# A chunked scan with all decay products on VectorE and a new order of work on four engines

**Profiler page.** The page is one execution under the profiler, slowest core; times in us unless marked ns, Lnnn a source line. Parts: engine busy times, 40 slices in busy tenths (PEclk is TensorE's granted clock), DMA queues, the critical chain, the costliest instruction groups (busy, mean ns, idle before and its releaser), DMA issues. The chain is left out here.

```text
span 394.2 us, 11448 instructions
## 1 busy us (share of the span) xinstructions
PE 342.0 (87%) x5008; PEld 193.9 (49%) x5008; DVE 254.7 (65%) x506; ACT 198.9 (50%) x329; POOL 93.9 (24%) x99
## 2 busy tenths in 40 slices
PE   3469987999799998999999988999799988987773
PEld 1134654565544754465644754465544754545430
DVE  3744676658557786668457786668647785637534
ACT  1033554475536655474536655474636654483531
POOL 2400244003420234003420234003520234002500
PEclk9759996999879998999779998999879996999855
DMA  8852215110260225111260225111330225020202
GB/s 280 187 133 72 58 37 117 46 34 5 58 161 14 78 57 121 43 35 57 58 162 13 79 57 117 46 33 59 77 90 13 78 55 111 2 59 33 58 0 106
DMA packets 21265, 28.58 MB, mean 72 GB/s; under 512 B 15328, under 2 KB 15328, under 8 KB 21216
## 3 DMA queue, kind: packets, MB, share of 16 engines
q1 hardware_dynamic: 21216, 27.86, 26.9%
HBM read 8.19 MB, written 4.19 MB: 31 GB/s over the span
## 5 line engine op out<-in xcount | busy, mean ns | idle before, releaser
L1079 PE MATMUL ba<-gmat,xdt 64*32 64x64 f32 x2048 | 46.9, 237 | 13.7 <-DVE gmat L587 11.0
L1079 PEld LDWEIGHTS ba<-gmat,xdt 64*32 64x32 f32 x2048 | 34.5, 116 | 40.5 <-issue 24.8
L334 POOL TENSOR_TENSOR gs<-gs,mhalf 128x1 f32<-128x1 f32 x16 | 8.8, 548 | 133.6 <-DVE gs L407 133.6
L348 POOL TENSOR_TENSOR xdt<-xbt,g_dt 128x256 f32<-128x256 f32 x32 | 22.1, 716 | 74.9 <-DVE xd L556 74.9
L958 PE MATMUL fa<-uu,conv_w 128*128 128x512 f32 x64 | 34.1, 614 | 0.0
L959 PE MATMUL fa<-uu,conv_w 128*128 128x512 f32 x64 | 32.6, 591 | 0.0
L587 DVE TENSOR_TENSOR gmat<-bb,cbs 128x512 f32<-128x512 f32 x32 | 21.3, 686 | 17.1 <-ACT bb L795 16.9
L769 ACT ACTIVATE xbc<-fa,wgt 128x512 f32<-128x512 f32 x32 | 21.7, 679 | 13.2 <-PE fa L959 13.2
L362 POOL TENSOR_TENSOR gmat<-gmat,cbs 128x512 f32<-128x512 f32 x16 | 20.3, 1267 | 32.1 <-ACT gmat L795 32.1
L339 POOL TENSOR_TENSOR x<-x_in,x 128x1024 f32<-128x1024 f32 x7 | 16.5, 2360 | 39.3 <-DVE x L468 39.3
L764 ACT ACTIVATE zs<-fa 128x512 f32<-128x512 f32 x16 | 9.6, 597 | 29.0 <-PE fa L948 29.0
(11 more groups left out here) (144 smaller groups left out, 751.9 us busy)
## 6 DMA issues: line engine op xcount, KB each, us to landing
uu<-u SPq DMA_DIRECT2D x32, 256.0 KB, 4.0
x_in<-in_x SPq DMA_DIRECT2D x8, 512.0 KB, 5.4
ystack<-mlp SPq DMA_DIRECT2D x16, 256.0 KB, 3.9
out<-res SPq DMA_DIRECT2D x8, 512.0 KB, 3.1
rrow<-in_rrows SPq DMA_DIRECT2D x4, 512.0 KB, 8.9
ct<-xbc SPq DMA_DIRECT2D x16, 128.0 KB, 2.3
wgt<-in_weight SPq DMA_DIRECT2D x1, 803.5 KB, 6.3
cst<-in_const SPq DMA_DIRECT2D x1, 520.0 KB, 4.5
```

Source lines behind the costliest of these rows:

```text
L348: nc.gpsimd.tensor_tensor(xdt[:, b, :, :, at:at + HDIM], turned_x(b)[:, :, odd::2, :], per_head(g_dt[:, :], b)[:, :, odd::2, :], ALU.mult)\
L1079: last = mm(ba[r:r + 2 * HDIM, s, j * SUB:(j + 1) * SUB], xdt[steps, b, i, pair, odd * 2 * HDIM:(odd + 1) * 2 * HDIM], gmat[i][steps, b, 2 ...
```

**Starting point.**

| | before |
|---|---|
| median of 3 runs | 397.27 us |
| profiled execution | 396.02 us, span 394.2 us |
| TensorE busy (PE) | 342.0 us, 87% |
| weight loads (PEld) | 193.9 us, 49% |
| VectorE busy (DVE) | 254.7 us, 65% |
| ScalarE busy (ACT) | 198.9 us, 50% |
| GpSimd busy (POOL) | 93.9 us, 24% |
| mean granted TensorE clock | 0.894 |

**Computes.**

```python
x = x + dct2d(group_norm(x))                 # two products with a 32x32 cosine matrix
u = group_norm(x)                            # as 1024 tokens x 64 channels
z0, x0, z, xBC, dt = split(u @ in_proj_w.T)  # 64, 64, 64, 128, 4 columns
dt = softplus(dt + dt_bias)
xs, B, C = split(silu(causal_conv(xBC, 4 taps) + conv_b))   # 64, 32, 32
# scan over the 1024 tokens, 4 heads of 16 channels, state 32:
h = h * exp(dt * A) + dt * x_t * B_t
y_t = C_t . h
y = (y + D * xs) * silu(z)
y = y * rsqrt(mean(y * y) + eps) * norm_w
out = concat(silu(z0) * x0, y) @ out_proj_w.T
s = sigmoid(relu(mean(out) @ se_w1.T + b1) @ se_w2.T + b2)
return x + out * s
```

**Patch.** All eight products go to VectorE, straight from the four PSUM banks, and GpSimd's `main` is gone. Two of the four banks swap places. The order of the calls changes on VectorE, ScalarE and TensorE; `out_sum` and `state_y` are called for one half at a time; some waits of TensorE move to other calls. The small results of the output gate move from the bank `fsm` to `fa`.

```diff
--- before.py
+++ after.py
@@ -72,12 +72,12 @@
 
 def on_pool(v):
 
-    return v % 4 == 3
+    return v < 0
 
 
 def products(n, v):
 
-    return CHUNKS * 3 // 4 * n + v + 1 - (v + 1) // 4
+    return CHUNKS * n + v + 1
 
 
 def products_pool(n, v):
@@ -162,10 +162,10 @@
         bsm = ps("bsm", [P, HALF])
         ba = ps("ba", [P, 2, HALF])
         bb = ps("bb", [P, 2, HALF])
-        diff_banks = bb[:, 0, :], bb[:, 1, :], bsm[:, :], fa[:, 1, :]
+        diff_banks = bb[:, 0, :], bb[:, 1, :], fa[:, 1, :], bsm[:, :]
         entering = bsm[:, 0:STATE * LINKS].rearrange("p (a k) -> p a k", k=LINKS)
         dt_ps = fsm[:, 128:128 + CHUNKS * SIDE]
-        se1_ps, se2_ps = fsm[0:32, 16:17], fsm[:, 17:18]
+        se1_ps, se2_ps = fa[0:32, 0, 0:1], fa[:, 0, 1:2]
         sums_ps = bsm[:, 0:GCOLS]
         total_ps = fsm[:, 32:32 + SUBS]
         csum_t = bsm[0:GCOLS, 2 * GCOLS:2 * GCOLS + P]
@@ -356,21 +356,12 @@
                 pool.wait_ge(t1_ready, 2 * n + s + 1)
                 nc.gpsimd.tensor_tensor(td[:, cols], td[:, cols], e_ch[:, cols], ALU.add).then_inc(td_ready, 1)
 
-            def main(n, v):
-
-                pool.wait_ge(l_ready, CHUNKS * n + v + 1)
-                nc.gpsimd.tensor_tensor(gmat[v][:, :, :, :], gmat[v][:, :, :, :],
-                                        cbs[:, :, v, :].unsqueeze(2).to_broadcast([P, 2, HEADS, SUB]), ALU.mult)\
-                    .then_inc(gp_ready, 1)
-
             def step(n, p):
                 norm(n + 1, 0)
                 x_dt(n)
                 residual(n + 1, 1 - p)
-                main(n, 3)
                 norm(n + 1, 1)
                 direct_add(n, 0)
-                main(n, 7)
                 direct_add(n, 1)
 
             norm(0, 0)
@@ -383,9 +374,7 @@
             for n in range(1, PAIRS - 1):
                 step(n, n % 2)
             x_dt(PAIRS - 1)
-            main(PAIRS - 1, 3)
             direct_add(PAIRS - 1, 0)
-            main(PAIRS - 1, 7)
             direct_add(PAIRS - 1, 1)
 
         @block.vector
@@ -648,19 +637,19 @@
                 if later(n):
                     y_norm(n - 1, 0)
                 state(n)
+                dct_out(m)
                 if later(n):
                     y_norm(n - 1, 1)
-                dct_out(m)
                 main(n, range(0, 2))
+                state_y(n, 0)
                 if later(n):
                     out_mean(n - 1)
-                state_y(n, 0)
-                main(n, range(2, 3))
+                norm2_stats(m)
+                main(n, range(2, 4))
+                state_y(n, 1)
+                norm_var(m, 1)
                 if later(n):
                     out_relu(n - 1)
-                norm2_stats(m)
-                state_y(n, 1)
-                norm_var(m, 1)
                 main(n, range(4, 5))
                 norm_shift(m, 1)
                 main(n, range(5, 8))
@@ -705,7 +694,7 @@
             main(PAIRS - 1, range(0, 2))
             state_y(PAIRS - 1, 0)
             state_y(PAIRS - 1, 1)
-            main(PAIRS - 1, range(2, 7))
+            main(PAIRS - 1, range(2, 8))
             gated_y(PAIRS - 1, 1, 0)
             out_mean(PAIRS - 2)
             gated_y(PAIRS - 1, 1, 1)
@@ -813,11 +802,10 @@
                 act.wait_ge(yln_ready, 2 * n + s + 1)
                 nc.scalar.activation(ba[:, s, :], ba[:, s, :], ACT.Exp, scale=-0.5).then_inc(yr_ready, 1)
 
-            def out_sum(n):
-                for s in range(2):
-                    act.wait_ge(o_done, 2 * n + s + 1)
-                    nc.scalar.activation(out_of(n)[:, s * HALF:(s + 1) * HALF], out_bank(n, s), ACT.Identity,
-                                         accum_out=osum[:, s:s + 1]).then_inc(o_ready, 1)
+            def out_sum(n, s):
+                act.wait_ge(o_done, 2 * n + s + 1)
+                nc.scalar.activation(out_of(n)[:, s * HALF:(s + 1) * HALF], out_bank(n, s), ACT.Identity,
+                                     accum_out=osum[:, s:s + 1]).then_inc(o_ready, 1)
 
             def out_exp(n):
                 act.wait_ge(se2_done, n + 1)
@@ -835,19 +823,21 @@
                 if later(n):
                     y_rms(n - 1, 0)
                     y_rms(n - 1, 1)
+                direct(n, 1)
                 cb(n)
+                main(n, range(0, 2))
                 decay_exp(n, 0)
-                main(n, range(0, 2))
                 if later(n):
-                    out_sum(n - 1)
+                    out_sum(n - 1, 0)
                 decay_exp(n, 1)
-                main(n, range(2, 4))
+                main(n, range(2, 3))
+                if later(n):
+                    out_sum(n - 1, 1)
+                main(n, range(3, 6))
+                norm2(m)
                 if later(n):
                     out_exp(n - 1)
-                direct(n, 1)
-                main(n, range(4, 5))
-                norm2(m)
-                main(n, range(5, 8))
+                main(n, range(6, 8))
                 gates_exp(m)
                 gates_ln(m)
                 nc.scalar.preload_act_table_set(silu)
@@ -873,20 +863,22 @@
             sums(PAIRS - 1)
             y_rms(PAIRS - 2, 0)
             y_rms(PAIRS - 2, 1)
+            direct(PAIRS - 1, 1)
             cb(PAIRS - 1)
-            direct(PAIRS - 1, 1)
+            main(PAIRS - 1, range(0, 2))
             decay_exp(PAIRS - 1, 0)
-            main(PAIRS - 1, range(0, 2))
             decay_exp(PAIRS - 1, 1)
-            main(PAIRS - 1, range(2, 5))
-            out_sum(PAIRS - 2)
-            main(PAIRS - 1, range(5, 8))
+            out_sum(PAIRS - 2, 0)
+            main(PAIRS - 1, range(2, 6))
+            out_sum(PAIRS - 2, 1)
+            main(PAIRS - 1, range(6, 8))
             y_square(PAIRS - 1, 0)
             y_rms(PAIRS - 1, 0)
             y_square(PAIRS - 1, 1)
             y_rms(PAIRS - 1, 1)
             out_exp(PAIRS - 2)
-            out_sum(PAIRS - 1)
+            out_sum(PAIRS - 1, 0)
+            out_sum(PAIRS - 1, 1)
             out_exp(PAIRS - 1)
 
         @block.tensor
@@ -903,8 +895,6 @@
                 norm(m, 0)
 
             def norm2(m):
-                if later(m):
-                    pe.wait_ge(se_exp, m - 1)
                 norm(m, 1)
 
             def dct1(m):
@@ -931,15 +921,15 @@
             def project_z0(m, s):
                 if s == 0:
                     pe.wait_ge(dct_ready, m + 1)
+                    if later(m):
+                        pe.wait_ge(se_exp, m - 1)
                 elif later(m):
                     pe.wait_ge(g_ready, products(m - 1, 4))
                 mm((fa, bb)[s][:, 0, :], W["z0"], u[:, s * HALF:(s + 1) * HALF], start=True, stop=True).then_inc(z0_done, 1)
 
             def project_x0(m, s):
-                if s == 0:
-                    pe.wait_ge(l_ready, CHUNKS * m)
-                elif later(m):
-                    pe.wait_ge(g_ready, products(m - 1, 5))
+                if later(m):
+                    pe.wait_ge(g_ready, products(m - 1, 6 - s))
                 mm((fa, bb)[s][:, 1, :], W["x0"], u[:, s * HALF:(s + 1) * HALF], start=True, stop=True).then_inc(x0_done, 1)
 
             def project_z(m):
@@ -963,7 +953,7 @@
 
 
                 pe.wait_ge(gate_ready, m + 1)
-                pe.wait_ge(e_ready, 2 * m)
+                pe.wait_ge(l_ready, CHUNKS * m)
                 mm(bsm[:, 0:GCOLS], C["suf"], g_a[:, :], start=True, stop=True)
                 mm(csum_t, g_a[:, :], C["tri"], start=True, stop=True).then_inc(gsum_done, 1)
 
@@ -1011,29 +1001,28 @@
                                   xbt[b][r, k, at:at + STATE], start=True, stop=True)
                 last.then_inc(s_done, 1)
 
-            def state_y(n):
-
-                pe.wait_ge(st_ready, n + 1)
+            def state_y(n, s):
+
+                if s == 0:
+                    pe.wait_ge(st_ready, n + 1)
                 if n == PAIRS - 1:
                     pe.wait_ge(yn_ready, 4 * n)
-                for s in range(2):
-                    if later(n) and n < PAIRS - 1:
-                        pe.wait_ge(o_ready, 2 * n - 1 + s)
-                    for j in range(1 - s, CHUNKS):
-                        q = s * CHUNKS + j
-                        for b in range(2):
-                            for half in range(2):
-                                at = (1 - b) * CH + half * STATE
-                                r = slice(at, at + STATE)
-                                y_at = b * CH + half * STATE
-                                last = mm(ba[y_at:y_at + STATE, s, j * SUB:(j + 1) * SUB], st_t[r, q - 1, :],
-                                          (ct if at == BROW[b] else xbc)[b][r, q * SUB:(q + 1) * SUB], start=True, stop=True)
-                    last.then_inc(yi_done, 1)
+                elif later(n):
+                    pe.wait_ge(o_ready, 2 * n - 1 + s)
+                for j in range(1 - s, CHUNKS):
+                    q = s * CHUNKS + j
+                    for b in range(2):
+                        for half in range(2):
```

(42 more changed lines are left out.)

**After the run.** Change in run time: -6.9%.

The changed kernel takes 370.81 us (median of 4 runs, 368.95 to 372.83), against 397.14 us for the kernel before on the same chip. The ratio is 0.931, with a 95% interval of 0.9213 to 0.9408: about 26 us, or 7%, faster. The profiled execution took 369.18 us, with a span of 367.4 us. Medians are over all runs, while the ratios leave out a run that lies more than 1.5% above the fastest of its kernel.

What follows compares the result with a forecast made beforehand. TensorE was taken to bound each pair's middle. Gains of 1.0, 0.5 and 1.8 us less 0.7 us leave 2.6 us per pair, 18 us in seven pairs: 397 becomes about 380 us, range 368 to 395.

Steps and rivals of the forecast that it cites:

- clock term: In each pair's middle, TensorE has 7.3 us of work at half clock, 3.7 at full; a denser middle may save 1.8.
- Removed waits: TensorE, per pair: 1.0 of 1.4 us of waits before L1079 taken back, and all 0.5 us lost from 182 to 184.
- VectorE's two added products per pair: Products 3 and 7 move from GpSimd, adding some 1.4 us of VectorE work per pair; half, 0.7 us, counted as cost.
- the first differences ahead of the second DCT: On TensorE, the first two difference matmuls fill part of a stretch in which it reaches only 1.49 us in 2.
- the DCT's last transpose ahead of the y norm: Ahead of the y norm's second half, so residual, second norm's statistics and u start earlier, releasing the projections; no separate size.
- the copy of the direct term on ScalarE moved out of the products: On ScalarE, the copy moves from the middle of the products into earlier idle time; no size of its own.
- The way to slower: VectorE's output mean delays u by 1.5 us in seven pairs, clock still falls: about 408 us; slower by over 2%: 0.12.

**Why the prediction was right, and where its sum was off.**

The main cause is the place of one instruction in ScalarE's queue, and it shows in full only together with the rest of the new order. The kernel before wrote u, the normed input of the next pair's projections, ahead of the exponent of chunk 5. Writing u has to wait for the second norm, while the exponent's input was ready. TensorE then waited up to 1.8 us per pair for the product made from this exponent, and around that place its granted clock fell from full (2.4 GHz) to half (1.2 GHz) in every pair. The new order takes that exponent first. With u put back ahead of it and all else as in the new kernel, the time rises from 370.81 to 392.42 us: 21.6 of the 26.3 us gained. With the exchange as the only change to the old kernel, about 12 us are gained (ratio 0.969).

The forecast of 380 us, with a range of 368 to 395, held with 370.81 us measured. It was right that waits for the decay products would go and that the clock would rise with them. It was partly luck, since the exchange that carried the gain was not in it, and since two errors in its clock term largely cancel.

- **Removed waits: 1.0 us per pair before the chunk products and 0.5 us at the turned state, in seven pairs 10.5 us.** Too small: TensorE's idle time fell by 14.0 us, from 52.2 to 38.2. Idle time before the chunk products fell from 13.7 to 2.5 us over the kernel, 11.2 us, so the whole 1.4 us per pair went and not 1.0. The 0.5 us at the state was mostly not gained: a new wait for ScalarE's output sum, 0.43 us per pair, took its place.
- **Clock: half of the 3.7 us that the work at half clock costs per pair, 1.8 us, in seven pairs 12.6 us.** TensorE's busy time fell by 12.8 us at the same number of matmuls, so the size was right. But the 3.7 us were read from the pair with the longest slow stretch of the seven (10.2 us, where the others have 3.4 or 6.8), and three quarters of the time at half clock went and not half: from some 44 to some 10 us in seven pairs. That the clock is a cost of its own is shown by a run in which the wait was brought back and then filled with 35 matmuls whose results are not used: 381.50 us with them, 392.42 us without.
- **VectorE's two added products per pair were to cost 0.7 us per pair, 4.9 us.** This term failed. With the new order and the two products left on GpSimd the kernel took 370.77 us, with them on VectorE 370.81 us: no cost and no gain. In the old order, the move of the products alone gave a ratio of 1.006 to the kernel before, some 2 us slower.
- **Which part of the order does it.** The forecast named three moves: the first differences ahead of the second DCT, the DCT's last transpose ahead of the y norm so that u comes earlier, and the copy of the direct term on ScalarE moved out of the products. It did not name the exchange of u and the exponent. With the transpose put back behind the y norm the time was 371.45 us, not to be told from 370.81. Nor does an earlier u carry the gain: it starts only 0.5 us earlier in its pair than before, and just as early in the run of 392.42 us. With only the exchange made in the old kernel, TensorE's wait for VectorE's products fell from 11.0 to 1.0 us with the direct term's copy in its old place, so that copy did not hold them up. The copy and the differences were not tried by themselves.
- **Why the exchange alone gives only half.** In the old order with the exchange, the clock still fell in four of seven pairs, against two in the new kernel, and pairs at full clock took about 1 us longer. Which of the other moves makes that difference stays open, as does what lets the clock fall in one pair and not in the next: in the new kernel it fell once behind waits of at most 0.43 us.
- **The way to slower: VectorE's output mean ahead of the second norm, delaying u by 1.5 us per pair, 408 us.** It did not come. VectorE does wait there, for 0.51 us in one pair looked at, but u starts 0.5 us earlier than before and TensorE waits for u for only 0.2 us more over the whole kernel (3.0 against 2.8 us).

**What to carry to other kernels.**

On an engine that works through one queue, an instruction that waits for a long chain holds up all that is ready behind it; look for an engine that idles ahead of work whose input is there, and put that work first, even if the engine then waits longer in sum. When TensorE's granted clock falls around a wait in each round of a loop, count the stretch at half clock with the wait: in this kernel, filling the wait gave back 10.9 of 21.6 us, so the clock was worth about as much as the wait itself. Judge by the clock inside the loop, since 17 us at half clock ahead of the first round lowered the mean clock and cost no more than 0.5 us. Whether an elementwise product sits on VectorE or on an engine 1.85 times slower (1267 against 686 ns) matters only if somebody waits for it; with the two products on GpSimd in the new order TensorE waited for one once, for 0.7 us.

**What was not expected of the hardware.**

More work made the kernel faster. Matmuls without any use, put into a wait of 0.8 to 1.7 us per pair, took 10.9 us off a kernel of 392.42 us, because the granted clock then stayed at 1.00 in all but one of the pairs from 50 to 330 us. The section "HAM oscillation — how this bites in real kernels" of the Trainium skill's page "TensorE: Matmul & The Clock Gate" describes a loop whose wait in each round throttles the clock anew. The rows here agree in six of the seven pairs without fillers, and the seventh kept the full clock with a wait of 1.30 us. The kernel before, where it came in all seven, shows that it can happen in a kernel whose TensorE is busy for 87% of the span.

The fall of the clock also differs from pair to pair with the same order. In the kernel after, one pair had 6.8 us at half clock and took 42.87 us, and the one from 249.50 us had none and took 39.69 us, with like waits around it (0.34 us, and 0.43 or 0.42 us). That is probably part of why four runs of it range over 3.9 us: the two longer ones, of 372.83 and 372.45 us, have mean clocks of 0.927 and 0.949, the two shorter ones 0.957.
